# Loading constants and first operands behind x, and stacked keys between the experts' weights

## The diff under test

The first attention's weights and its first two turns of context are issued in the block that loads x, right behind x, and then 26 constants of the later stages, which stay in SBUF to the end; all of them are counted on one semaphore. The later blocks lose those loads and wait on that semaphore instead. In the expert block the six thirds of the stacked keys are issued one behind each load of experts 2 to 7, and the rows of ones behind the load of expert 8; GpSimd writes the first row of ones in the routing block.

```diff
+class Constants:
+    def __init__(self, nc, sp, d):
+        self.nc, self.sources, self.s_in = nc, [], sp.sem("const")
...
+        self.experts = {e: tile(f"experts{e}", [P, NT, e], f"expert_ids{e}") for e in (E0, E1)}
+        self.router = {e: tile(f"router{e}", [P, e], f"L{k}_router_wT") for k, e in enumerate((E0, E1))}
+        self.rb = tile("rb", [P, NT, E0], "L0_router_b")
+        self.before, self.ones, self.lanes = (tile(n, [P, P], n) for n in ("before", "ones", "lanes"))
+        self.tile_row, self.entry = tile("tile_row", [P, NTILE], "tile_row"), tile("entry", [P, ENTRIES], "entries")
+        self.lane, self.tile_ids = tile("lane", [P, 1], "lane"), tile("tile_ids", [P, NTILE, E1], "tile_ids")
+        self.wrow, self.wcol = tile("wrow", [P, C], "L1_norm_weight"), tile("wcol", [P, 1], "L1_norm_weight_col")
+        self.wqT, self.bq = tile("wqT", [P, C], "L1_W_qT"), tile("bq", [P, 1], "L1_b_q")
+        self.wkT, self.bk = tile("wkT", [P, C], "L1_W_kT"), tile("bk", [P, 1], "L1_b_k")
+        self.wvT, self.bvc = tile("wvT", [P, C], "L1_W_vT"), tile("bvc", [P, P], "L1_b_v")
+        self.wo_plain, self.bo = tile("wo_plain", [P, C], "L1_W_oT_plain"), tile("bo", [P, C], "L1_b_o")
+        self.woT = tile("woT", [P, 2, C], "L1_W_oT")
+        self.sel, self.own = tile("sel", [P, 2, P], "sum_rows"), tile("own", [P, 2, P], "own_rows")
+        self.own_pair = tile("own_pair", [P, H * T], "pair_rows")
+
+    def load(self, sync):
+        for t, source in self.sources:
+            sync.dma_start(t[:], source).then_inc(self.s_in, 16)
+
+    def wait(self, engine):
+        engine.wait_ge(self.s_in, 16 * len(self.sources))
...
         def load(sync, i, u):
-            if not first:
-                sync.wait_ge(s_sc, 2 * i + u - 1)
...
+            sync.wait_ge(s_sc, 2 * i + u - 1)
+            vin.keys(sync, 2 * i + u, u)
+            sync.wait_ge(s_A, 2 * i + u - 1)
+            vin.sides(sync, 2 * i + u, u)
...
         block = nc.Block()
         with block:
-            @block.sync
-            def _(sync):
-                for dst, src in ((wvkT, "L0_W_vkT"), (wlk, "L0_W_lk"), (wvvT, "L0_W_vvT"), (wlvT, "L0_W_lvT"),
-                                 (bvk, "L0_b_vk"), (blk, "L0_b_lk"), (bvv, "L0_b_vv"), (blv, "L0_b_lv")):
-                    sync.dma_start(dst[:], d[src]).then_inc(s_w, 16)
-                for u in range(2):
-                    load(sync, 0, u)
...
         def _(sync):
-            if bias is not None:
-                sync.dma_start(rb[:], d[bias]).then_inc(s_rb, 16)
-            for dst, src in sources:
-                sync.dma_start(dst[:], d[src]).then_inc(s_w, 16)
...
                 load(0)
                 load(1)
-                early.stack(sync)
                 for e in range(2, E0):
                     load(e)
+                    if e < 2 + 2 * NTH:
+                        early.stack(sync, e - 2)
+                    if e == 2 + 2 * NTH:
+                        early.fill_ones(sync)
...
-            for dst, src, sem in ((wqT, "L1_W_qT", s_wq), (bq, "L1_b_q", s_wq), (wkT, "L1_W_kT", s_wk),
-                                  (bk, "L1_b_k", s_wk)):
-                sync.dma_start(dst[:], d[src]).then_inc(sem, 16)
             load_ctx(0, 0)
-            for dst, src in loads:
-                sync.dma_start(dst[:], d[src]).then_inc(s_w, 16)
+            sync.dma_start(mask32[:], d["pair_mask"]).then_inc(s_w, 16)
...
                 for b, (lo, _) in enumerate(HALVES):
                     sync.dma_start(x[lo:lo + T, :, :], tiles[b]).then_inc(s_in, 16)
+                vin.weights(sync)
+                vin.keys(sync, 0, 0)
+                vin.sides(sync, 0, 0)
+                vin.keys(sync, 1, 1)
+                vin.sides(sync, 1, 1)
+                consts.load(sync)
```

More of the change, by code:

```diff
@@ L101, in layer_norm @@
         psT = sp.ps("psT", [P, 2, 512])
-        s_dve, s_var, s_sd, s_xn, s_T, s_cp, s_rw = (
-            sp.sem(n) for n in ("dve", "var", "sd", "xn", "T", "cp", "rw"))
+        s_dve, s_var, s_sd, s_xn, s_T, s_cp = (
+            sp.sem(n) for n in ("dve", "var", "sd", "xn", "T", "cp"))
         block = ctx.enter_context(nc.Block())
@@ L148, in _ @@
                     if q == 1:
-                        pe.wait_ge(s_rw, 16)
+                        consts.wait(pe)
                     pe.wait_ge(s_cp, q)
@@ L154, in _, with weights, keys, sides @@
                 logits(nc, pe, xnT, router, psL, NT // 4 - 1)
-def vision_language_attention(nc, x, xnT, ident, tanh_g, rowmask, d):
+class VisionInputs:
+    def __init__(self, nc, sp, d):
+        self.nc, self.d = nc, d
+        self.wvkT, self.wlk, self.wvvT, self.wlvT = (sp.sb(n, [P, C]) for n in ("wvkT", "wlk", "wvvT", "wlvT"))
+        self.bvk, self.blk = (sp.sb(n, [P, 1]) for n in ("bvk", "blk"))
+        self.bvv, self.blv = (sp.sb(n, [P, C]) for n in ("bvv", "blv"))
+        self.ctxT = [sp.sb(f"ctxT{u}", [P, 2, S]) for u in range(2)]
+        self.side = [sp.sb(f"side{u}", [P, 2, NCH, C + TP]) for u in range(2)]
+        self.s_w = sp.sem("w")
+        self.s_cT, self.s_cN = [sp.sem(f"cT{u}") for u in range(2)], [sp.sem(f"cN{u}") for u in range(2)]
+    def weights(self, sync):
+        for dst, src in ((self.wvkT, "L0_W_vkT"), (self.wlk, "L0_W_lk"), (self.wvvT, "L0_W_vvT"),
+                         (self.wlvT, "L0_W_lvT"), (self.bvk, "L0_b_vk"), (self.blk, "L0_b_lk"),
+                         (self.bvv, "L0_b_vv"), (self.blv, "L0_b_lv")):
+            sync.dma_start(dst[:], self.d[src]).then_inc(self.s_w, 16)
+    def keys(self, sync, tile, u):
+        sync.dma_start(self.ctxT[u][:], self.d["ctxT"][bass.ds(2 * tile, 2)].rearrange("b c s -> c b s")
+                       ).then_inc(self.s_cT[u], 16)
+    def sides(self, sync, tile, u):
+        for b in range(2):
+            sync.dma_start(self.side[u][:, b, :, 0:C],
+                           self.d["ctx"][bass.ds(2 * tile + b, 1)].rearrange("o k j c -> k (o j) c")
+                           ).then_inc(self.s_cN[u], 16)
+def vision_language_attention(nc, x, xnT, ident, tanh_g, rowmask, vin, d):
     with ExitStack() as ctx:
         sp = Space(nc, ctx, "va")
-        wvkT, wlk, wvvT, wlvT = (sp.sb(n, [P, C]) for n in ("wvkT", "wlk", "wvvT", "wlvT"))
-        bvk, blk = (sp.sb(n, [P, 1]) for n in ("bvk", "blk"))
-        bvv, blv = (sp.sb(n, [P, C]) for n in ("bvv", "blv"))
+        wvkT, wlk, wvvT, wlvT, bvk, blk = vin.wvkT, vin.wlk, vin.wvvT, vin.wlvT, vin.bvk, vin.blk
+        bvv, blv, ctxT, side = vin.bvv, vin.blv, vin.ctxT, vin.side
         vkT = sp.sb("vkT", [P, NT * P])
@@ L170, in vision_language_attention @@
         cb = sp.sb("cb", [P, NT])
-        ctxT = [sp.sb(f"ctxT{u}", [P, 2, S]) for u in range(2)]
-        side = [sp.sb(f"side{u}", [P, 2, NCH, C + TP]) for u in range(2)]
         q_now = [sp.sb(f"q_now{u}", [P, P]) for u in range(2)]
@@ L185, in vision_language_attention @@
         psV = sp.ps("psV", [P, 512])
-        s_w, s_cT, s_cN = sp.sem("w"), [sp.sem(f"cT{u}") for u in range(2)], [sp.sem(f"cN{u}") for u in range(2)]
+        s_w, s_cT, s_cN = vin.s_w, vin.s_cT, vin.s_cN
         s_vk, s_vkc, s_q, s_qc, s_v, s_vc, s_cb, s_cbc = (
@@ L197, in load @@
         def load(sync, i, u):
-            tile, first = 2 * i + u, isinstance(i, int) and i == 0
-            if not first:
-                sync.wait_ge(s_sc, 2 * i + u - 1)
[L202 to L209, removed]
+            sync.wait_ge(s_sc, 2 * i + u - 1)
+            vin.keys(sync, 2 * i + u, u)
+            sync.wait_ge(s_A, 2 * i + u - 1)
+            vin.sides(sync, 2 * i + u, u)
         quarter = [psS[:, 0, :], psS[:, 1, :], psS[:, 2, :], psA[:]]
@@ L433, in _, with __init__, tile @@
                 add(NT - 1, 1)
+class Constants:
+    def __init__(self, nc, sp, d):
+        self.nc, self.sources, self.s_in = nc, [], sp.sem("const")
+        def tile(name, shape, source):
+            t = sp.sb(f"c_{name}", shape)
+            self.sources.append((t, d[source]))
+            return t
+        self.experts = {e: tile(f"experts{e}", [P, NT, e], f"expert_ids{e}") for e in (E0, E1)}
[17 more added lines that the diff above has]
+        engine.wait_ge(self.s_in, 16 * len(self.sources))
 class FirstKeys:
-    def __init__(self, nc, sp, d):
-        self.nc, self.d = nc, d
+    def __init__(self, nc, sp, consts, d):
+        self.nc, self.d, self.consts = nc, d, consts
+        self.wkT, self.bk = consts.wkT, consts.bk
         self.kd = nc.dram_tensor("k_parts", (2, NTH, NPAIR, 3, 2, HD, KT), BF16, kind="Internal").ap()
@@ L444, in __init__ @@
         self.s_mid, self.s_kp = [sp.sem(f"mid{i}") for i in range(NTH)], [sp.sem(f"kp{i}") for i in range(NTH)]
-        self.s_hi = sp.sem("hi")
+        self.s_hi, self.s_one, self.s_ones = (sp.sem(n) for n in ("hi", "one", "ones"))
     def room(self, sp):
         self.ctxT = [sp.sb(f"ek_ctxT{u}", [P, S]) for u in range(2)]
-        self.wkT, self.bk = sp.sb("ek_wkT", [P, C]), sp.sb("ek_bk", [P, 1])
         self.s_in = sp.sem("ek_in")
```

(97 more changed lines are left out.)

30 lines of the change are left out of this document (8 added, 22 removed).

## The program it belongs to

```python
x = x + tanh(g_xattn[0]) * vision_language_attention(layernorm(x), ctx)  # softmax, and its transpose back
x = x + tanh(g_ffn[0]) * experts_16_top2_capacity280(layernorm(x))       # gelu, 128 -> 512 -> 128
x = x + tanh(g_xattn[1]) * attention_16_heads(layernorm(x), ctx)         # head size 8
x = x + tanh(g_ffn[1]) * (n + alpha * experts_8_top2(rmsnorm(n)))        # n = layernorm(x); silu, hidden 352
```

## Where the time went without the edit

| What | Value |
|---|---|
| Median of three runs | 1537.2 us |
| Profiled execution: time / span | 1543.17 us / 1541.4 us |
| TensorE busy | 1237.0 us, 80% of the span |
| VectorE busy | 972.8 us, 63% |
| ScalarE busy | 629.9 us, 41% |
| GpSimd busy | 433.4 us, 28% |
| Mean granted TensorE clock | 0.915 of full speed |
| Issue of x by SyncE | 3.04 to 3.96 us |
| First layer norm starts | 10.84 us |
| Projections of the first attention start | 28.17 us |
| First turn of the first attention starts | 45.98 us |
| Routing block starts | 249.5 us |
| Expert block: first issue | 282.68 us |
| Second attention: first issue | 423.85 us |

### One profiled run, no edit

How to read it: one execution, slowest core, us unless ns; L and a number is a source line. 1 busy time by engine, 2 the same in 40 slices (tenths; PEclk the granted TensorE clock), 3 DMA queues, 4 the chain that set the end, 5 groups by cost and what they waited for, 6 DMA issues and landing times. The chain is left out here.

```text
span 1541.4 us, 37800 instructions
## 1 busy us (share of the span) xinstructions
PE 1237.0 (80%) x13724; PEld 810.3 (53%) x13725; DVE 972.8 (63%) x2220; ACT 629.9 (41%) x1023; POOL 433.4 (28%) x373
## 2 busy tenths in 40 slices
PE   3788885379168979999999999999999999944873
PEld 2555563257124646566665655656556555633652
DVE  3445556311567758777787877877778778665333
ACT  2111114134114535555556555555555555631331
POOL 0000003357112422232423324223233242003662
PEclk9999995589558989999999999999999999966997
DMA  4679855865256877878878777787787778121113
GB/s 127 203 247 307 266 178 155 176 155 145 62 140 183 190 192 148 167 160 161 158 154 171 159 156 156 157 164 156 154 163 162 158 154 158 29 62 54 40 38 90
DMA packets 276829, 233.20 MB, mean 151 GB/s; under 512 B 65409, under 2 KB 261769, under 8 KB 276652
## 3 DMA queue, kind: packets, MB, share of 16 engines
q1 hardware_dynamic: 271484, 222.20, 62.8%
q0 software_dynamic: 4480, 8.01, 2.1%
q10 hardware_dynamic: 816, 2.36, 0.4%
HBM read 180.80 MB, written 51.81 MB: 151 GB/s over the span
## 5 line engine op out<-in xcount | busy, mean ns | idle before, releaser
L1458 DVE TENSOR_REDUCE at_mx<-at_psR 112x1 f32<-112x500 f32 x768 | 484.4, 673 | 49.8 <-PE at_psR L1279 49.8
L1379 ACT ACTIVATE at_prob<-at_psS 128x896 f32<-128x896 f32 (+1 forms) x384 | 352.0, 917 | 184.1 <-PE at_psS L1319 180.0
L1279 PE MATMUL at_psR<-all_kst,at_qmx 96*112 96x500 bf16 x768 | 278.1, 406 | 24.8 <-POOL at_qmx L1529 8.6
L1319 PE MATMUL at_psS<-at_qst,all_kst 120*128 120x112 bf16 (+1 forms) x3072 | 217.9, 214 | 8.5 <-DVE at_qst L1473 7.9
L1337 PE MATMUL at_psO<-at_prob,at_val 128*17 128x112 f32 x6144 | 222.8, 263 | 0.6 <-ACT at_prob L1379 0.5
L1319 PEld LDWEIGHTS at_psS<-at_qst,all_kst 120*128 120x128 bf16 (+1 forms) x3072 | 187.4, 102 | 57.6 <-issue 31.2
L1518 POOL TENSOR_TENSOR at_kparts<-at_krest,at_zeros 128x500 bf16<-128x500 f32 x90 | 112.0, 1244 | 334.8 <-DVE at_krest L1451 334.8
L1337 PEld LDWEIGHTS at_psO<-at_prob,at_val 128*17 128x17 f32 x6144 | 124.9, 97 | 122.1 <-issue 101.2
L1395 ACT COPY at_val<-at_psR 128x256 f32<-128x256 f32 (+2 forms) x224 | 73.2, 342 | 229.8 <-PE at_psR L1287 229.8
L1279 PEld LDWEIGHTS at_psR<-all_kst,at_qmx 96*112 96x112 bf16 x768 | 85.4, 130 | 98.5 <-issue 55.2
L1529 POOL TENSOR_TENSOR at_qmx<-at_qraw,at_qmask 96x896 bf16<-96x896 bf16 x32 | 60.0, 1875 | 260.1 <-DMA at_qraw<-q_parts 260.1
(11 more groups left out here) (263 smaller groups left out, 1478.2 us busy)
## 6 DMA issues: line engine op xcount, KB each, us to landing
all_kst<-k_parts SPq DMA_DIRECT2D x96, 375.0 KB, 6.7
k_parts<-at_kparts SPq DMA_DIRECT2D x270, 125.0 KB
va_side<-in_ctx SPq DMA_DIRECT2D x32, 768.0 KB, 7.4
va_ctxT<-in_ctxT SPq DMA_DIRECT2D x16, 1500.0 KB
all_kst<-k_parts SPq DMA_DIRECT2D x96, 250.0 KB, 7.6
at_ctxT<-in_ctxT SPq DMA_DIRECT2D x32, 750.0 KB, 4.8
all_kst<-k_parts SPq DMA_DIRECT2D x96, 125.0 KB, 8.2
ff_w<-in_L_w SPq DMA_DIRECT2D x32, 256.0 KB, 2.8
```

The lines of the kernel that those rows point to most:

```text
L1279: last = nc.tensor.matmul(R[0:PW, 0:KT], qmx[w][:, PW * p:PW * p + PW], kst[w][0:SR, p, KT * i:KT * i + KT], start=True, stop=True)
L1319: last = nc.tensor.matmul(psS[0:n, j % 2, p // 4, PW * (p % 4):PW * (p % 4) + PW], kst[u][:, p, P * j:P * j + n], qst[u][:, PW * p:PW * p ...
L1379: nc.scalar.activation(prob[j % 2][0:n, :].rearrange("p (a q) -> p a q", a=2), psS[0:n, j % 2, :, 0:QW // 2], ACT.Exp).then_inc(s_exp, 1)
L1458: v.reduce_max(mx[:, i, p:p + 1], R[0:PW, 0:KT], axis=AX_X).then_inc(freed, 1)
```

## Measured

The edit cost 1.0% of the run time.

The changed kernel takes 1555.03 us (median of 4 runs, 1548.10 to 1569.65), beside 1539.31 us (median of 4 runs, 1533.19 to 1546.14) for the kernel before: a ratio of 1.010, 95% interval 1.0053 to 1.0148. It is slower by about 1%; 1534 us had been forecast. The execution profiled after the change is the fastest of its four: 1548.10 us, span 1546.3 us, mean granted TensorE clock 0.925. The one profiled before took 1543.17 us, so this pair is only 4.9 us apart where the medians are 15.7.

The account below looks back on a forecast made before the run. In four places the time was taken to be set by when loads are issued and land; +18 us in the opening and -21 us after it sum to -3 us, hence 1534 us, range 1519 to 1548 us.

Parts of the forecast that it names:

- The loss in the opening: Block that loads x: SyncE reaches the barrier late, layer norm 23 us later, about 5 us given back, net +18 us.
- The gain in the expert block: Expert stage: interleaved keys bring first rows 5 us sooner and save 7 of 10.4 us waited for weights, -12 us.
- The smaller gains: Routing about -2 us, the second attention's start -6 us, the last stage about -1 us.
- Routing: Expert routing: the biases are already resident, about -2 us, an estimate.
- The start of the second attention: First projection's 4.2 us wait mostly goes and query stores are issued without ten loads queued ahead, -6 us.
- The last stage: End of the kernel: it loses small loads, about -1 us.
- The strongest way to the other side: Opening and experts: constants and turns also delay x, interleaved keys starve weights, only 10 us come back: 1546 us.

Follow-up runs that it names:

- the opening undone: The changed kernel with the first attention's weights and two turns issued in the projections' block again, the 26 constants behind its last turn: 1540.71 us, ratio 0.9955 to the kernel before.

## Afterwards

### Why the prediction missed

- **The main cause.** The kernel became slower because SyncE, which now issues 26 constants, eight weights and two turns of context in the block that loads x, leaves that block at 37.4 us instead of about 4. All engines leave a block together, so the first layer norm starts at 37.84 us instead of 10.84, though x has landed at 10.06. With these loads put back in later blocks, and the rest of the change kept, the kernel took 1540.71 us beside 1545.70 for the kernel before (ratio 0.9955), where the changed kernel had a ratio of 1.010. With 70 loads of 0.5 KB added behind x in the kernel before, the layer norm started at 40.84 us and the kernel took 1571.01 us (ratio 1.0164): what holds the block is the time that SyncE spends on issues, however few bytes they move.

- **The loss in the opening: right, with two sizes off that cancel.** It was put at 12 us for the constants plus 13 for the turns and 4 for the weights, hence a layer norm 23 us later and, since the weights are no longer waited for, a first turn over the context 18 us later. The layer norm came 27.0 us later and the first turn 18.7. The constants took 16.1 us and not 12, as the first two of them took 4.70 us behind the turns. More came back than the 5 us counted: from the layer norm's start to the projections 5.6 us, and from there to the first turn another 2.8 us. These 2.8 lie in the first eight matmuls of the projections, which took 3.5 us (49.59 to 53.10) instead of 6.3 (28.17 to 34.44, right behind the wait of 6.75 us for weights). With only the constants moved, to behind the last turn of the first attention, the first turn started at 49.29 us and the kernel took 1546.45 us (ratio 1.002): the constants account for 15.4 of the 18.7 us.

- **The gain in the expert block: this is the step that failed.** It was forecast to be 12 us shorter, 5 by earlier gathered rows and 7 of the 10.4 us waited for expert 2's weights. It was 1.1 us shorter (140.1 us against 141.2). The rows did come 6.5 us earlier (7.6 us after the block's first issue against 14.1). But the one wait of 10.4 us for weights became six waits of 13.1 us in all, where 3.4 were left by the forecast. The 750 KB of keys and 512 KB of weights of a step had to land within one expert's 4.7 us, six experts in a row: that would take about 275 GB/s, an estimate from these three numbers, and 215 GB/s were moved (315 to 345 us). And TensorE was busy 3.8 us longer with the same work, a term for which the sum had nothing: behind the three longest of the waits the granted clock was 0.58 to 0.60, and an expert's work took 6.2 to 6.4 us instead of 4.7. With the six pieces of keys spread over twelve experts (and the rows of ones moved to the end), the waits came to 3.5 us, TensorE's busy time in the block to 81.6 us instead of 85.9, and the block to 126.6 us. With the rows of ones alone moved, it took 138.4 us.

- **The smaller gains: nearly right.** Routing was forecast at 2 us and gave 1.1 (33.2 to 32.1 us). The start of the second attention was forecast at 6 us and gave 5.2 us up to its third load of context, and 3.6 us in the kernel with the opening undone. The last stage was forecast to gain 1 us from small loads that it no longer has, and stayed as it was (260.1 and 260.3 us from the last load of context to the end).

- **The sum and the range.** +18 - 21 = -3 us was forecast. The terms measure +18.7 in the opening, one more in the first attention (whose first 12 matmuls over the context took 4.43 us instead of 2.74), then -1.1, -1.1 and -5.2, which is the 12.5 us seen at the third load of context of the second attention. The expert block alone makes 10.9 us of the miss. The medians are 15.7 us apart, and the 3.2 us between are not assigned to any stage. The strongest way to the other side was told as x being held back and the weights starved, so that only 10 us come back, at 1546 us. The second half of it is what happened and the first did not: x landed at 10.06 us. By the traces 7.4 us came back, and the median, 1555.03 us, lies beyond that forecast as well; the runs of the changed kernel spread from 1548.10 to 1569.65 us.

### What to carry to other kernels

A load moved earlier is paid for in the stream that issues it: where blocks end in a barrier, ask when the issuing engine leaves the block, count its issues at about half a microsecond each, and put loads that nobody needs soon where that engine is idle anyway (here behind the last turn of the first attention). When a bulk transfer is cut up and laid between loads that are on the critical path, compare the bytes per step with the time of a step, and spread the pieces thin enough that no step waits. Several short waits can cost more than the long one they replace: here 13.1 us for 10.4, and 3.8 us more of work, since the clock fell behind the three longest of the six. No run joins the two remedies, the loads back in later blocks and the keys spread over twelve experts.

### What the runs showed of the hardware

- One issue by SyncE followed the other at 0.47 us for 24 constants between 0.5 and 448 KB (26.06 to 37.40 us), and at 0.52 us for loads of 4 bytes per partition (70 in 36.40 us). Behind large loads it took more: 4.70 us for two constants behind 6 MB of context, against 3.09 us for the same two behind the last turn's load. The Trainium skill, page DMA: Bandwidth & Descriptors, section Issuing engines are not separate DMA queues, calls the sequencer's time to initiate a transfer usually small relative to the transfer itself. For a single load the trace agrees: 0.43 us of issue beside 1.9 to 2.1 us until one of the seven constants of 64 KB issued from 30.80 us on had landed. But the landings overlap and the issues do not: 36.40 us of issue for 35 KB, and 16.1 us (21.31 to 37.40) for about 2 MB of constants, a rate of about 125 GB/s, where the same engines moved 215 GB/s in the expert block (315 to 345 us).
- A load of an expert's weights (256 KB) took 2.8 us from issue to landing with no keys beside it (median of 24, 324 to 400 us of the kernel before), 10.2 us with keys behind every expert's load (median of 15, 317 to 360 us of the changed kernel), and 6.0 us with keys behind every second one (median of 18, same stretch).
- The granted clock of TensorE came out at 0.58 to 0.60 of full speed in the stretches right behind waits of 2.17, 3.04 and 3.94 us, and at 0.63 in the first turn (64.60 to 69.20 us), whose 12 matmuls took 4.43 us instead of 2.74. That last one is no cost of the change: of the three kernels that differ from the changed one only in when the expert block's keys and ones are issued, two took 2.73 us for the same 12 and one took 4.43.
- In the projections, six matmuls right behind the wait for weights took 5.49 us in the kernel before and 4.51 in the one with the opening undone, against 2.81 us in the changed kernel, which does not wait for weights there. The granted clock read 0.60 there with the opening undone (28.30 to 32.60 us), but 1.00 in the kernel before, so the reading can miss what the matmuls' times show. It was not the context's transfers: a later six took 2.74 us in the kernel before, with 290 GB/s moving (34.40 to 37.00 us), and 2.74 in the changed kernel with nothing moving (52.30 to 56.50 us).
- The loop of the second attention, the same work in eight profiles, took from 812.3 to 821.2 us, about 1%. A single profiled pair can be off by 9 us from this alone, more than half of what the change cost, and the starts of the blocks are the safer thing to compare.
